# The output projection of six chunks in split fp32r with a transposed output, in a retention and mixture-of-experts kernel

## The chip, the cores and the metric

The kernel runs on one core of one Trainium2 chip. The metric is the device time of one execution in microseconds. In the views, PE is TensorE, PEld its weight load, DVE is VectorE, ACT is ScalarE, POOL is GpSimd and SP is SyncE, which issues the plain DMAs.

## The reference, cut to what matters

The input x has 2 batches of 1024 tokens with 128 features. A retention layer is followed by a layer of 8 experts of which each token uses one.

```python
x = x + attn(layernorm(x))
x = x + moe(layernorm(x))
# attn, H = 8 heads, D = 64, V = 128, 1024 tokens
q, k, v, g = xn @ Wq.T, xn @ Wk.T, xn @ Wv.T, xn @ Wg.T      # q, k rotated
scores = (q @ k.T) * D ** -0.5 * decay                       # causal
o = scores @ v                                               # per head
o = (o - mean(o)) * rsqrt(var(o) + EPS) * gn_weight + gn_bias
out = (o * silu(g)) @ Wo.T                                   # (tokens, 1024) @ (1024, 128)
# moe: assign = argmax(x @ centroids.T); then LayerNorm, W1, relu, W2, residual of that expert
```

The change touches `(o * silu(g)) @ Wo.T`, called the output projection here.

## The kernel before

The 1024 tokens of each batch are cut into 8 chunks of 128 (n = 0 to 7), and both batches (b = 0, 1) are handled in the same step. Every engine runs its own function `step(n, ...)` for n = 0 to 6 and then `last_step()` for n = 7. Engines are held together by semaphores only, and each executes its instructions in the order written. Step n does the retention of chunk n, the projections of chunk n + 1, the normalisation of chunk n + 2's input, the output projection and residual of chunk n - 1, and the sending of the rows of chunk n - 2 to an expert's bucket in DRAM. Flags `prev` and `prev2` leave the parts for n - 1 and n - 2 out of the first steps: step 0 has neither, step 1 has no rows to send.

The order on TensorE (`step`, from line 838 on) is: scores, `turn_z(n - 1)` (transposes of the normalised heads, line 750), `project_qk(n + 1)` (line 686 to 688), `retain(n, 0)` (lines 806 and 811), `project_g(n + 1)`, `retain(n, 1)`, `project_out(n - 1)` (line 792), `update_state(n, 0)` and `update_state(n, 1)` (line 820), `turn_x2(n - 1)` (line 828), `project_v(n + 1)`, `logits(n - 1)`, `x_turn(n + 2)` (line 693), `turn_qk(n + 1)` (line 758). The projections q, k, v and g already use the split form `split3`: a value is held as a rounded fp32r part (hi) and the rest (lo), and hi·hi, hi·lo and lo·hi are summed in PSUM. `project_out` multiplies plain fp32.

The order on ScalarE is: `weigh_heads(n - 1, 0..3)` (line 549, scale and bias of the transposed heads into `yT`), `open_gate(n + 1)` (silu into `sg`, line 542), `normalise_x(n + 2)` (line 519), `normalise_heads(n, 0)` (line 530, eight heads of batch 0 into `z`), `normalise_heads(n, 1)` for four heads, `copy_x2` (line 555), the other four heads, `copy_v`, `x_high`, `copy_logits`, `copy_qk` (line 569).

The order on GpSimd is: `gate` 0 and 1 (`yT` times `sg`, line 380), `rotate(n + 1, 0..3)` (sum of the two halves of a rotated q or k, line 374), `gate` 2 and 3, `to_bucket` (two indirect DMAs, line 398), `rstd_heads(n, 0)` and `rstd_heads(n, 1)` (a power and a product, lines 364 and 369), `rstd_tokens(n - 1)` (line 364), `add_rows(n - 1)` (line 413). GpSimd's and ScalarE's steps 2 to 5 are in a loop.

VectorE masks the scores, multiplies for the rotation (lines 1069 and 1072; the second product goes to one of two `rot_sin` buffers), takes the statistics of the heads (lines 1078 and 1046 to 1051, 1081), adds the residual (`add_residual`, line 1168), takes the token statistics, adds the state (line 1103), copies v, and chooses the experts (lines 1139 to 1146).

`normalise_heads(n, b)` waits for `rstd_heads(n, b)`. `turn_x2(n - 1)` waits for the residual and for batch 0's normalised heads, since it writes into a bank that these are read from:

```python
if prev:
    pe.wait_ge(z_done, 2 * n + 1)
    turn_x2(n - 1, bankU[0][0])
```

SyncE loads inputs, and then fills the DRAM buckets with ones from the tile `fill` (8 DMAs of 2112 KB, one of 924 KB); after the second fill it issues the experts' weights `w1`, `w2` (2048 KB each), `b1` and `b2_rep`.

Of the kernel before, what the change touches and what calls it, by code (L numbers as in the profile page):

```python
# [11 lines left out]
ALU = mybir.AluOpType  # L12
# [82 lines left out]
def preln_retention_moe_kernel(nc, x_in, wqkvg_in, wo_in, gn_in, cen_in, lng_in, lnb_in,  # L95
                               w1_in, b1_in, w2_in, b2_in, const_in, out):
    ctx = ExitStack()
    with ctx:
# [10 lines left out]
        w_raw = sb("w_raw", [P, 3072])  # L109
# [10 lines left out]
        b2_rep = sb("b2_rep", [P, E * HID])  # L120
# [7 lines left out]
        rot_sin = sb("rot_sin", [P, 2, 512])  # L128
# [6 lines left out]
        yT = sb("yT", [P, H, B * P])  # L135
# [4 lines left out]
        fill = sb("fill", [P, 2 * ROW])  # L140
# [46 lines left out]
        erow = w_raw[:, 0:LOADS * ROW].rearrange("p (r n) -> p r n", r=LOADS)  # L187
# [14 lines left out]
        early_h_bank = [bankU[0][1], bankU[1][0]]  # L202

# [40 lines left out]
        zT_mm, za_done, y_done, y_dve = sem("zT_mm"), sem("za_done"), sem("y_done"), sem("y_dve")  # L244
        wo_mm, x2_done = sem("wo_mm"), sem("x2_done")
# [28 lines left out]
        def _(sp):  # L274

            def load_experts():

                sp.dma_start(w1[:, :], w1_in).then_inc(w1_in_sem, 16)
                sp.dma_start(w2[:, :, :, :], w2_in).then_inc(w2_in_sem, 16)
                sp.dma_start(b1[:, :], b1_in).then_inc(b_in[0], 16)  # L280
                sp.dma_start(b2_rep[:, :], b2_in.partition_broadcast(P)).then_inc(b_in[1], 16)
# [65 lines left out]
        def _(pool):  # L347
# [23 lines left out]
            def rotate(n, i):  # L371

                pool.wait_ge(rot_mul, 4 * n + i + 1)
                pool.tensor_tensor(rotated(n, i), rotated(n, i), rot_sin[:, i % 2, :], ALU.add).then_inc(rot_add, 1)  # L374
# [107 lines left out]
            links = 2  # L482
            base = chain["n"]
            with pool.Fori(2, NC - 2) as n:
                chain.update(base=(n - 2) * links + base, n=0)
                step(n, True, True)
                assert chain["n"] == links, chain["n"]
            chain.update(base=(NC - 4) * links + base, n=0)
            step(NC - 2, True, True)
# [22 lines left out]
        def _(act):  # L512
# [58 lines left out]
            def step(n, prev, next2):  # L571
                if prev:
                    for j in range(4):
                        weigh_heads(n - 1, j)
                open_gate(n + 1, prev)
# [9 lines left out]
                if prev:  # L585
# [66 lines left out]
            step(0, False, True)  # L652
            step(1, True, True)
# [29 lines left out]
        def _(pe):  # L683
# [111 lines left out]

            def retain(n, b, prev):
# [40 lines left out]
            def step(n, odd, prev2, prev, next2):  # L837
# [128 lines left out]
            pe.wait_ge(wo_in_sem, 16)  # L966
# [67 lines left out]
        def _(eng):  # L1034
# [23 lines left out]
            def rotate(n, i):  # L1058
# [11 lines left out]
                if i >= 2:  # L1070
                    eng.wait_ge(rot_add, 4 * n + i - 1)
                eng.tensor_tensor(rot_sin[:, i % 2, :].rearrange("p (h s d) -> p h s d", h=H, s=2), src[:, :, ::-1, :], sin,  # L1072
# [92 lines left out]
            def add_residual(n):  # L1165
# [3 lines left out]
                                  bankA[:, 0:B * HID].rearrange("p (b d) -> p b d", b=B), ALU.add).then_inc(x2_done, 1)  # L1169
# [27 lines left out]
            def step(n, prev2, prev, next2):  # L1197
# [7 lines left out]
                if prev:  # L1205
                    add_residual(n - 1)
# [52 lines left out]
            def last_step():  # L1259
# [8 lines left out]
                add_residual(n - 1)  # L1268
# [171 lines left out]
```

## Time and profile before

| | before |
|---|---|
| median of 3 runs | 295.5 us (293.6 to 295.66) |
| profiled execution | 295.25 us |
| its span, first to last instruction | 293.4 us |
| busy PE, PEld | 266.9 us (91%), 245.9 us (84%) |
| busy DVE, ACT, POOL | 225.4 us (77%), 161.5 us (55%), 168.8 us (58%) |
| mean granted TensorE clock | 0.983 of full speed |
| bytes moved by DMA | 39.53 MB |

The busy shares are sums over the whole span. The profiled execution lies 0.25 us below the median and has 1.85 us outside its span. A busy PE is modelled from overlapping matmuls, so the distance from one group's start to the next group's start says more than the busy time.

### The profile page before, as it was taken

The numbers are of one execution on the slowest core, as the hardware profiler recorded it, in microseconds if no ns is written. First come the engines' busy times: TensorE is split into PE (matmuls) and PEld (weight loads), VectorE is DVE, ScalarE is ACT, GpSimd is POOL, SyncE is SP. The second block draws the span as 40 slices with busy tenths as digits, with TensorE's granted clock in tenths as the row PEclk, the third lists the DMA queues.
The fourth block names the chain that finished last, engine by engine and source line by source line (L and its number), as shares of the span: only waits on it lengthen the run. The fifth ranks groups of instructions, "written<-read, shape, count | busy, mean of one in ns | idle before, by whom it ended". The sixth has DMA issues, their size and how long they took to land. (4 is left out here: it accounts for less than half of the span.)

```text
span 293.4 us, 7294 instructions
## 1 busy us (share of the span) xinstructions
PE 266.9 (91%) x2349; PEld 245.9 (84%) x2349; DVE 225.4 (77%) x798; ACT 161.5 (55%) x389; POOL 168.8 (58%) x173
## 2 busy tenths in 40 slices
PE   0999989999997999999999999999995789899990
PEld 0868868999996999889988989998895779799990
DVE  3599888787887697779678887978786665799980
ACT  3751575477337734971685477329616536566630
POOL 3476626851977098439727970984175556355552
PEclk9999999999999999999999999999998799999997
DMA  6999999999950001000100000010075211553100
GB/s 179 336 343 365 407 429 383 384 385 384 384 177 18 2 2 37 2 0 0 37 0 0 18 18 1 2 38 2 0 243 174 74 39 64 148 146 94 52 21 0
DMA packets 20797, 39.53 MB, mean 135 GB/s; under 512 B 2449, under 2 KB 8724, under 8 KB 20384
## 3 DMA queue, kind: packets, MB, share of 16 engines
q1 hardware_dynamic: 19264, 35.95, 35.7%
q0 software_dynamic: 1504, 3.22, 3.2%
q8 instruction: 15, 0.25, 0.4%
q14 instruction: 14, 0.11, 0.1%
HBM read 17.70 MB, written 21.92 MB: 135 GB/s over the span
## 5 line engine op out<-in xcount | busy, mean ns | idle before, releaser
L380 POOL TENSOR_TENSOR yT<-yT,sg 128x512 f32<-128x512 f32 x27 | 34.7, 1306 | 51.3 <-ACT yT L549 42.9
L530 ACT ACTIVATE z<-bankU,small 128x128 f32<-128x128 f32 x124 | 45.5, 485 | 27.0 <-POOL small L369 27.0
L364 POOL TENSOR_TENSOR small<-small,half_row 128x8 f32<-128x8 f32 (+3 forms) x27 | 38.4, 1422 | 24.1 <-DVE small L1295 9.3
L549 ACT ACTIVATE yT<-bankU,gn 128x256 f32<-128x256 f32 x64 | 30.0, 575 | 14.0 <-PE bankU L750 14.0
L1078 DVE BATCH_NORM_STATS2 st_u<-bankU 128x6 f32<-128x128 f32 x128 | 26.9, 281 | 7.6 <-PE bankU L811 7.5
L811 PE MATMUL bankU<-v_sb,prob 128*128 128x128 f32 x256 | 32.6, 281 | 0.0
L811 PEld LDWEIGHTS bankU<-v_sb,prob 128*128 128x128 f32 x256 | 29.9, 191 | 1.8
L493 POOL DMA_INDIRECT out<-sg,w_raw x18 | 17.5, 970 | 18.8 <-DVE sg L1397 18.5
L792 PE MATMUL bankA<-wo,yT 128*128 128x128 f32 x224 | 26.2, 275 | 0.0
L792 PEld LDWEIGHTS bankA<-wo,yT 128*128 128x128 f32 x224 | 25.6, 192 | 0.0
L542 ACT ACTIVATE sg<-bankD 128x512 f32<-128x512 f32 (+1 forms) x8 | 4.8, 597 | 33.1 <-PE bankD L688 33.1
L374 POOL TENSOR_TENSOR rot_q<-rot_q,rot_sin 128x512 f32<-128x512 f32 x16 | 20.5, 1284 | 2.9 <-DVE rot_sin L1072 2.9
L1385 DVE TENSOR_SCALAR sg<-bankU,b_cur 128x128 f32<-128x128 f32 x72 | 20.3, 343 | 1.4 <-PE bankU L999 0.7
L398 POOL DMA_INDIRECT bucket<-rows,to_row x16 | 16.4, 1024 | 7.8 <-issue 5.5
L374 POOL TENSOR_TENSOR rot_k<-rot_k,rot_sin 128x512 f32<-128x512 f32 (+1 forms) x16 | 20.6, 1287 | 0.0
L750 PE MATMUL bankU<-cst,z 128*128 128x128 f32 x128 | 17.6, 295 | 2.7 <-ACT z L530 2.7
L999 PE MATMUL bankU<-sg,qkT 128*128 128x128 f32 x144 | 19.0, 275 | 0.0
L1018 PE MATMUL bankU<-v_sb,sg 128*128 128x128 f32 x144 | 18.9, 275 | 0.0
L750 PEld LDWEIGHTS bankU<-cst,z 128*128 128x128 f32 x128 | 15.4, 151 | 3.6 <-ACT z L530 2.8
L668 ACT ACTIVATE qkT<-w 128x512 f32 x18 | 11.3, 629 | 12.3 <-PE bankU L999 10.2
L999 PEld LDWEIGHTS bankU<-sg,qkT 128*128 128x128 f32 x144 | 17.5, 192 | 0.0
L1018 PEld LDWEIGHTS bankU<-v_sb,sg 128*128 128x128 f32 x144 | 17.4, 192 | 0.0
(245 smaller groups left out, 758.8 us busy)
## 6 DMA issues: line engine op xcount, KB each, us to landing
bucket<-fill SPq DMA_DIRECT2D x8, 2112.0 KB, 21.4
w<-in_w SPq DMA_DIRECT2D x2, 2048.0 KB, 22.3
w_raw<-bucket SPq DMA_DIRECT2D x23, 132.0 KB, 2.1
cst<-in_w SPq DMA_DIRECT2D x10, 256.0 KB, 3.7
cst<-in_constants SPq DMA_DIRECT2D x1, 1536.0 KB, 10.9
w_raw<-in_wqkvg SPq DMA_DIRECT2D x2, 512.0 KB, 7.1
bucket<-fill SPq DMA_DIRECT2D x1, 924.0 KB, 17.9
x_all<-in_x SPq DMA_DIRECT2D x2, 384.0 KB, 8.5
```

The lines of the kernel that those rows point to most:

```text
L364: return pool.tensor_tensor(out_ap, in_ap, half_row[:, 0:in_ap.shape[1]], ALU.pow)
L374: pool.tensor_tensor(rotated(n, i), rotated(n, i), rot_sin[:, i % 2, :], ALU.add).then_inc(rot_add, 1)
L380: pool.tensor_tensor(y, y, sg[:, ds(n % 2, 1), 2 * j:2 * j + 2, :].rearrange("p a h n -> p (a h n)"), ALU.mult).then_inc(y_done, 1)
L530: a = act.activation(z[:, b, h * V:(h + 1) * V], bankU[b][h % 2][:, (h // 2) * V:(h // 2 + 1) * V], ACT.Identity, scale=rs_u[:, b, h:h + 1 ...
L549: a = act.activation(yT[:, h, :], bankU[j // 2][j % 2][:, (h % 2) * 256:(h % 2) * 256 + 256], ACT.Identity, scale=gn[:, 0, h:h + 1], bias= ...
L750: mm = pe.transpose(bankU[j // 2][j % 2][:, c:c + P], z[:, b, h * V:(h + 1) * V], ident)
L792: mm = pe.matmul(bankA[:, b * HID:(b + 1) * HID], yT[:, h, b * P:(b + 1) * P], wo[:, h, :], start=(h == 0), stop=(h == H - 1))
L811: mm = pe.matmul(bankU[b][par][:, p * V:(p + 1) * V], prob[:, b, par, p * P:(p + 1) * P], v_sb[:, b, h * V:(h + 1) * V], start=not prev, s ...
L999: mm = pe.matmul(bankU[0][k % 2][:, c * P:(c + 1) * P], w1_cur[:, k % 2, c * P:(c + 1) * P], exT[:, k % 2, :], start=True, stop=True)
L1018: mm = pe.matmul(bankU[1][k % 2][:, 0:HID], hidT[:, k % 2, c, :], w2_cur[:, k % RING, c * HID:(c + 1) * HID], start=(c == 0), stop=(c == F ...
L1078: ins = eng.bn_stats(st_u[:, b, h, :], bankU[b][h % 2][:, (h // 2) * V:(h // 2 + 1) * V])
L1385: ins = eng.tensor_scalar(hidT[:, k % 2, c, :], bankU[0][k % 2][:, c * P:(c + 1) * P], b1_cur[:, k % RING, c:c + 1], 0.0, ALU.add, ALU.max)
```

## The change

Chunks 0 to 5 get a new output projection. `wo` is split once, between steps 0 and 1: ScalarE rounds it to `wo_hi` and GpSimd subtracts to get `wo_lo`. In each step with `prev`, GpSimd first does four `gate` products, ScalarE rounds each result into `yT_hi` (`y_high`), and GpSimd subtracts in four instructions (`y_low`). TensorE multiplies weights as the stationary operand against both batches at once (24 matmuls of 256 columns); the result is output-feature by token, so ScalarE copies it out (`copy_out`, behind batch 0's heads in its order) and TensorE transposes it back (`turn_out`, between the two `update_state`). GpSimd's four `rotate` move behind the two indirect DMAs and between its powers, with four `rot_sin` buffers for two and without VectorE's wait. `yT_hi` and `wo_hi` take the place of `w_raw`, `yT_lo` that of `yT`, `wo_lo` that of `b2_rep`; `fill` lies in `w1`. SyncE waits for all fills, then loads the experts' weights, and `b2_rep` after the sixth split projection. GpSimd's loop is written out. Chunk 6 and chunk 7 keep the fp32 projection.

```diff
@@ sync
             for n in range(NC):
-                if n == 2:
-                    load_experts()
                 sp.dma_start(blocks[:, :, n, :], ...).then_inc(fill_in[n], 16)
...
+            for n in range(NC):
+                sp.wait_ge(fill_in[n], 32 if n == NC - 1 else 16)
+            load_experts()
+            sp.wait_ge(outT_mm, NC - 2)
+            sp.dma_start(b2_rep[:, :], b2_in.partition_broadcast(P)).then_inc(b_in[1], 16)
@@ gpsimd
+            def y_low(n, j):
+                pool.wait_ge(y_hi_done, 4 * n + j + 1)
+                heads = slice(2 * j, 2 * j + 2)
+                pool.tensor_tensor(yT_lo[:, heads, :], yT[:, heads, :], yT_hi[:, heads, :].bitcast(F32),
+                                   ALU.subtract).then_inc(y_lo_done, 1)
             def step(n, prev2, prev):
                 if prev:
-                    gate(n - 1, 0)
-                    gate(n - 1, 1)
-                for i in range(4):
-                    rotate(n + 1, i)
-                if prev:
-                    gate(n - 1, 2)
-                    if prev2:
-                        rows_ready(n - 2)
-                    gate(n - 1, 3)
+                    for j in range(4):
+                        gate(n - 1, j)
+                    for j in range(4):
+                        y_low(n - 1, j)
                 if prev2:
+                    rows_ready(n - 2)
                     to_bucket()
                 rstd_heads(n, 0)
+                rotate(n + 1, 0)
                 rstd_heads(n, 1)
+                rotate(n + 1, 1)
                 if prev:
                     rstd_tokens(n - 1)
+                rotate(n + 1, 2)
+                rotate(n + 1, 3)
+                if prev:
                     add_rows(n - 1, prev2)
...
             step(0, False, False)
+            pool.wait_ge(wo_hi_done, 1)
+            pool.tensor_tensor(wo_lo[:, :, :], wo[:, :, :], wo_hi[:, :, :].bitcast(F32), ALU.subtract).then_inc(wo_lo_done, 1)
             step(1, False, True)
@@ scalar
+            def y_high(n, j):
+                act.wait_ge(y_done, 4 * n + j + 1)
+                heads = slice(2 * j, 2 * j + 2)
+                act.activation(yT_hi[:, heads, :], yT[:, heads, :], ACT.Copy).then_inc(y_hi_done, 1)
+            def copy_out(n):
+                act.wait_ge(outT_mm, n + 1)
+                act.activation(x2T[:, :, :].rearrange("p b t -> p (b t)"), bankA[:, 0:B * P], ACT.Copy).then_inc(outT_done, 1)
...
                     for j in range(4):
                         weigh_heads(n - 1, j)
+                    for j in range(4):
+                        y_high(n - 1, j)
...
                 normalise_heads(n, 0, range(H)).then_inc(z_done, 1)
...
-                normalise_heads(n, 1, range(HP))
+                if prev:
+                    copy_out(n - 1)
+                normalise_heads(n, 1, range(H)).then_inc(z_done, 1)
                 if prev:
                     copy_x2(n - 1, bankU[0][0])
-                normalise_heads(n, 1, range(HP, H)).then_inc(z_done, 1)
...
             step(0, False, True)
+            act.wait_ge(wo_in_sem, 16)
+            act.wait_ge(v_lo_done, 1)
+            act.activation(wo_hi[:, :, :], wo[:, :, :], ACT.Copy).then_inc(wo_hi_done, 1)
+            act.wait_ge(w_lo_done, 3)
             step(1, True, True)
@@ tensor
+            def project_out_split(n):
+                pe.wait_ge(y_lo_done, 4 * n + 4)
+                o = bankA[:, 0:B * P]
+                for h in range(H):
+                    pe.matmul(o, wo_hi[:, h, :], yT_hi[:, h, :], start=(h == 0), stop=False)
+                    pe.matmul(o, wo_lo[:, h, :], yT_hi[:, h, :], start=False, stop=False)
+                    mm = pe.matmul(o, wo_hi[:, h, :], yT_lo[:, h, :], start=False, stop=(h == H - 1))
+                mm.then_inc(outT_mm, 1)
+            def turn_out(n):
+                pe.wait_ge(outT_done, n + 1)
+                for b in range(B):
+                    mm = pe.transpose(bankA[:, (B + b) * P:(B + b + 1) * P], x2T[:, b, :], ident)
+                mm.then_inc(wo_mm, 1)
...
                     pe.wait_ge(sg_done, 4 * n + 8)
-                    project_out(n - 1)
+                    project_out_split(n - 1)
                 update_state(n, 0, odd)
+                if prev:
+                    turn_out(n - 1)
                 update_state(n, 1, odd)
...
-            pe.wait_ge(wo_in_sem, 16)
+            pe.wait_ge(wo_lo_done, 1)
             pe.wait_ge(cen_done, 1)
             step(1, 1, False, True, True)
@@ vector
-                if i >= 2:
-                    eng.wait_ge(rot_add, 4 * n + i - 1)
-                eng.tensor_tensor(rot_sin[:, i % 2, :]...
+                eng.tensor_tensor(rot_sin[:, i, :]...
...
-                    add_residual(n - 1)
+                    add_residual(n - 1, B * P)
```

## Rows read from the trace of the kernel before

**Rows 1.** Windows by step: stretch, length, PE busy, clock, DMA share, GB/s.
```profile
69.40:98.60 29.20, 27.12 (x256) 24.90 (x256) 22.44 (x76) 16.48 (x41) 17.79 (x17) 1.00 0.56 197
125.30:152.20 26.90, 26.75 (x251) 24.65 (x250) 21.68 (x74) 16.12 (x40) 17.63 (x17) 1.00 0.03 10
```

**Rows 2.** Timeline of TensorE in step 4: start, duration, line, tiles, idle before.
```profile
127.32 1.97 PE L750 MATMUL bankU<-cst,z 128*128 128x128 f32 x16
...
135.04 0.36 PE L686 MATMUL bankD<-xT_hi,w_hi 128*128 128x256 f32 x1
...
137.73 0.28 PE L688 MATMUL bankA<-xT_hi,w_lo 128*128 128x256 f32 x1
...
140.92 3.74 PE L792 MATMUL bankA<-wo,yT 128*128 128x128 f32 x32
144.58 1.09 PE L820 MATMUL bankB<-v_sb,rot_k 128*64 128x128 f32 x16
145.51 1.04 PE L820 MATMUL bankC<-v_sb,rot_k 128*64 128x128 f32 x16
146.70 0.44 PE L828 MATMUL bankU<-cst,x 128*128 128x128 f32 x2
```

**Rows 3.** Timeline of ScalarE in step 4.
```profile
143.75 4.29 ACT L530 ACTIVATE z<-bankU,small 128x128 f32<-128x128 f32 x12 [2.54 <-POOL small L369]
147.87 0.45 ACT L555 ACTIVATE x2T<-bankU 128x256 f32<-128x256 f32 x1
```

**Rows 4.** Timeline of GpSimd in step 4.
```profile
129.27 2.57 POOL L380 TENSOR_TENSOR yT<-yT,sg 128x512 f32<-128x512 f32 x2 [6.87 <-ACT yT L549]
131.78 1.29 POOL L374 TENSOR_TENSOR rot_q<-rot_q,rot_sin 128x512 f32<-128x512 f32 x1
...
139.40 1.06 POOL L398 DMA_INDIRECT bucket<-rows,to_row  x1 [0.15 <-issue]
...
141.75 1.68 POOL L364 TENSOR_TENSOR small<-small,half_row 128x8 f32<-128x8 f32 x1
143.51 0.21 POOL L369 TENSOR_TENSOR small<-small 128x8 f32<-128x8 f32 x1
...
146.89 1.01 POOL L364 TENSOR_TENSOR small<-small,half_row 128x4 f32<-128x4 f32 x1 [1.04 <-DVE small L1163]
```

**Rows 5.** Timeline of VectorE in step 4.
```profile
137.98 1.30 DVE L1047 TENSOR_TENSOR small<-st_u 128x8 f32<-128x8 f32 x1
...
144.80 0.42 DVE L1168 TENSOR_TENSOR x<-x_all,bankA 128x256 f32<-128x256 f32 x1 [0.95 <-PE bankA L792]
...
146.72 0.68 DVE L1103 TENSOR_TENSOR state<-bankB,state 128x512 f32<-128x512 f32 x1
```

**Rows 6.** The operations nearest to the split of wo, by line.
```profile
L474 POOL TENSOR_TENSOR w_lo<-w_raw,w_hi x1: 2386/2386/2386, 12.4 to 12.4; 128x1024 fp32r<-128x1024 f32 x1
...
L638 ACT ACTIVATE w_hi<-w_raw 128x1024 fp32r<-128x1024 f32 x2 | 2.1, 1052 | 1.9 <-DMA w_raw<-in_wqkvg 1.9
```

**Rows 7.** Timelines of GpSimd, TensorE and ScalarE where step 0 ends.
```profile
37.13 1.64 POOL L364 TENSOR_TENSOR small<-small,half_row 128x8 f32<-128x8 f32 x1 [1.71 <-DVE small L1081]
...
40.79 0.63 PE L758 MATMUL bankC<-cst,rot_k 128*128 128x128 f32 x4
...
42.62 0.34 PE L775 MATMUL bankA<-qkT 64*128 64x128 f32 x1 [1.07 <-DVE centred L1326]
...
43.12 0.65 ACT L569 ACTIVATE qkT<-bankC 128x512 f32<-128x512 f32 x1
```

**Rows 8.** Timelines of GpSimd and TensorE in step 2.
```profile
85.35 1.18 POOL L398 DMA_INDIRECT bucket<-rows,to_row  x1 [1.79 <-issue]
...
92.81 0.44 PE L828 MATMUL bankU<-cst,x 128*128 128x128 f32 x2 [2.08 <-ACT z L530]
```

**Rows 9.** Windows of TensorE alone in the last step: length, busy, clock, DMA share, GB/s.
```profile
222.50:225.20 2.70, 0.04 (x1) 1.00 0.40 151
225.20:228.60 3.40, 3.37 (x17) 0.50 0.33 80
```

More of the change, by code:

```diff
@@ L108, in preln_retention_moe_kernel @@
         x_all = sb("x_all", [P, B, NC, HID])
-        w_raw = sb("w_raw", [P, 3072])
         w_hi = sb("w_hi", [P, 3072], F32R)
@@ L119, in preln_retention_moe_kernel @@
         w2 = sb("w2", [P, E, FC, HID])
-        b2_rep = sb("b2_rep", [P, E * HID])
         b1 = sb("b1", [P, E * FC])
@@ L127, in preln_retention_moe_kernel @@
         rot_k = sb("rot_k", [P, 2, B, 512])
-        rot_sin = sb("rot_sin", [P, 2, 512])
+        rot_sin = sb("rot_sin", [P, 4, 512])
         v_sb = sb("v_sb", [P, B, H * V])
@@ L134, in preln_retention_moe_kernel @@
         sg = sb("sg", [P, 2, H, B * P])
-        yT = sb("yT", [P, H, B * P])
         x2 = sb("x2", [P, B, HID])
@@ L139, in preln_retention_moe_kernel @@
         rows = sb("rows", [P, B, ROW])
-        fill = sb("fill", [P, 2 * ROW])
+        fill = w1[:, 0:2 * ROW]
         logit = sb("logit", [P, B, E])
@@ L186, in preln_retention_moe_kernel @@
         sgf = sg[:, :, :, :].rearrange("p a h n -> p (a h n)")
-        erow = w_raw[:, 0:LOADS * ROW].rearrange("p (r n) -> p r n", r=LOADS)
         eout = sgf[:, 1024:1536].rearrange("p (r n) -> p r n", r=RING)
@@ L202, in preln_retention_moe_kernel @@
         early_h_bank = [bankU[0][1], bankU[1][0]]
+        with nc.sbuf_tensor("w_raw", [P, 3072], F32) as w_raw, nc.sbuf_tensor("yT", [P, H, B * P], F32) as yT, \
+                nc.sbuf_tensor("b2_rep", [P, E * HID], F32) as b2_rep:
+            pass
+        erow = w_raw[:, 0:LOADS * ROW].rearrange("p (r n) -> p r n", r=LOADS)
+        yT_hi = sb("yT_hi", [P, H, B * P], F32R)
+        wo_hi = sb("wo_hi", [P, H, HID], F32R)
+        yT_lo = sb("yT_lo", [P, H, B * P], F32R)
+        wo_lo = sb("wo_lo", [P, H, HID], F32R)
         ident = cst[:, C_ID]
@@ L244, in preln_retention_moe_kernel @@
         zT_mm, za_done, y_done, y_dve = sem("zT_mm"), sem("za_done"), sem("y_done"), sem("y_dve")
+        wo_hi_done, wo_lo_done, y_hi_done, y_lo_done, outT_mm, outT_done = (
+            sem(n) for n in ("wo_hi_done", "wo_lo_done", "y_hi_done", "y_lo_done", "outT_mm", "outT_done"))
         wo_mm, x2_done = sem("wo_mm"), sem("x2_done")
@@ L280, in load_experts @@
                 sp.dma_start(b1[:, :], b1_in).then_inc(b_in[0], 16)
-                sp.dma_start(b2_rep[:, :], b2_in.partition_broadcast(P)).then_inc(b_in[1], 16)
             def load_keys_table(n0, n1, done):
@@ L373, in rotate @@
                 pool.wait_ge(rot_mul, 4 * n + i + 1)
-                pool.tensor_tensor(rotated(n, i), rotated(n, i), rot_sin[:, i % 2, :], ALU.add).then_inc(rot_add, 1)
+                pool.tensor_tensor(rotated(n, i), rotated(n, i), rot_sin[:, i, :], ALU.add).then_inc(rot_add, 1)
             def gate(n, j):
@@ L481, in _ @@
                 pool.wait_ge(fill_in[n], 16)
[L482 to L485, printed above, removed]
+            for n in range(2, NC - 1):
                 step(n, True, True)
-                assert chain["n"] == links, chain["n"]
-            chain.update(base=(NC - 4) * links + base, n=0)
-            step(NC - 2, True, True)
             last_step()
@@ L1069, in rotate @@
                 eng.tensor_tensor(dst, src, cos, ALU.mult)
-                if i >= 2:
-                    eng.wait_ge(rot_add, 4 * n + i - 1)
-                eng.tensor_tensor(rot_sin[:, i % 2, :].rearrange("p (h s d) -> p h s d", h=H, s=2), src[:, :, ::-1, :], sin,
+                eng.tensor_tensor(rot_sin[:, i, :].rearrange("p (h s d) -> p h s d", h=H, s=2), src[:, :, ::-1, :], sin,
                                   ALU.mult).then_inc(rot_mul, 1)
@@ L1163, in token_stats, with add_residual @@
                 eng.tensor_scalar(ve_z[:, B:2 * B], tmp_z[1], (1.0 + EPS) / P, EPS * EPS, ALU.mult, ALU.add).then_inc(z_var, 1)
-            def add_residual(n):
+            def add_residual(n, at):
                 eng.wait_ge(wo_mm, n + 1)
                 eng.tensor_tensor(x2[:, :, :], x_all[:, :, ds(n, 1), :].rearrange("p b a d -> p b (a d)"),
-                                  bankA[:, 0:B * HID].rearrange("p (b d) -> p b d", b=B), ALU.add).then_inc(x2_done, 1)
+                                  bankA[:, at:at + B * HID].rearrange("p (b d) -> p b d", b=B), ALU.add).then_inc(x2_done, 1)
             def add_last_residual(n):
@@ L1267, in last_step @@
                 head_stats(n, 1)
-                add_residual(n - 1)
+                add_residual(n - 1, 0)
                 token_stats(n - 1)
```

1 line of the change is left out of this document (removed).

## The prediction

> **What bounds the kernel now.** I read the windows by step first. A steady step lasts 26.9 us, of which TensorE is busy 26.75 at full clock [rows 1]: in the steps TensorE is the bound, and there are five of this kind (2 to 6). Step 2 alone lasts 29.2 [rows 1]. Then I read TensorE's timeline of step 4 for what each stage takes and what it waits for, and found that a second bound lies within a few tenths of the first: `turn_x2` starts at 146.70 [rows 2], and batch 0's eight normalised heads, for which it waits, run on ScalarE from 143.75, one every (147.87 - 143.75) / 12 = 0.343 us [rows 3], so the eighth starts at 146.15 and the bank is free at about 146.65. Followed back, ScalarE had waited 2.54 us for GpSimd's power and product [rows 3], which end at 143.72 [rows 4]; GpSimd had come to them after eight tensor operations and two indirect DMAs (129.27 to 141.75, [rows 4]); and the first of these waited 6.87 us for ScalarE's `yT`, which comes out of `turn_z`, started at 127.32 [rows 2]. So one chain, `turn_z` - `yT` - eight GpSimd operations - two DMAs - power - eight heads, closes on TensorE in every step with no slack. Step 2 shows what it does when it is later: the first indirect DMA there had 1.79 us idle before it, TensorE stood 2.08 us at `turn_x2`, and the step grew by 29.2 - 26.9 = 2.3 us [rows 1, 8].
>
> **The change, part by part.** TensorE's own work. The fp32 projection takes 144.58 - 140.92 = 3.66 us [rows 2]. 24 split matmuls of 256 columns are what `project_g` has: 137.73 - 135.04 plus one more is 2.8 us. Two transposes add 0.2 (`turn_z`'s sixteen take 1.97). The work falls by 3.66 - 2.8 - 0.2 = 0.65 us a step, 3.9 us over six steps. That is worth something only where TensorE sets the pace at that place.
>
> GpSimd's chain. Before the DMAs stood four gates and four rotated sums, now four gates and four `y_low`. All are 128x512 with two SBUF inputs, at about 1.25 us: (139.40 - 129.27) / 8 [rows 4]. `w_lo`, a subtraction into fp32r of twice the width, took 2.386 [rows 6], so 1.2 for this width. The power for batch 0 therefore comes at the same point of the step. Nothing is gained there, and `y_low` ends at about 139.3, 1.6 us ahead of where TensorE wants it (140.92), so that this wait costs nothing. `y_high` (four copies of some 0.6) lies in ScalarE's idle time after `yT`; if it were three times as slow it would delay `y_low`.
>
> The new wait. `copy_out` stands in ScalarE's queue behind batch 0's eight heads, so it starts at 143.75 + 8 x 0.343 = 146.5 and ends 0.45 later [rows 3], at 146.95, no matter how early the split projection is done. TensorE reaches `turn_out` at 140.92 + 2.8 + 0.93 = 144.65 and stands there 2.3 us. Behind it in TensorE's queue are 0.2 of `turn_out`, then `update_state(n, 1)`, 1.0 [rows 2], which before was done ahead of this wait, and then `turn_x2` at 146.95 + 0.2 + 1.0 = 148.15, against 146.70: 1.5 us later. The 0.65 us saved lies ahead of the wait and is lost in it.
>
> What is late next. VectorE's residual starts at about 146.95 + 0.44 = 147.4, when two transposes have left the array [rows 2]. From its start to the start of the state's addition is 146.72 - 144.80 = 1.92, and that takes 0.68 [rows 5], so bank B is free at 150.0; `project_v` wants it two of its four banks later, at 148.15 + 0.2 + 1.4 = 149.75 (six matmuls of 512 columns at twice the 0.117 of `project_g`'s), some 0.3 us early. A step grows by 1.5 + 0.3 = 1.8 us (bounds 1.2, if latencies overlap, and 2.4). The moved sums: batch 1's power comes one sum later, at about 145.0, and the second sum ends at 148.2. GpSimd then waits for the token statistics (147.4 + 1.92 + about 0.2), its power takes 1.01 [rows 4], and the third and fourth sum run from 150.5 to 153.0. `turn_qk` wants the last for the last 0.5 us of the step: 152.2 + 1.8 - 0.5 = 153.5 [rows 1]. Covered with half a microsecond; were they 1 us later, the step would be 0.5 longer. Five steps, 9.0 us (6 to 12). In step 1 no rows are sent, and GpSimd's powers come 141.75 - 139.40 = 2.35 us earlier than in a steady step, which covers 1.8: 0 (to 0.5).
>
> A rule weighed. VectorE's operation on eight numbers took 1.30 us while GpSimd multiplied [rows 5]. The Trainium skill (GPSIMD Engine Reference, Key points) says that GpSimd contends with VectorE instructions that have two SBUF inputs, and the trace agrees. By it the second rotated sum could hold up the token statistics; GpSimd ends that sum at about 148.2 and their sums begin a little later, so the sum would change by 0.3 a step at most.
>
> Between step 0 and step 1. TensorE now waits for `wo_lo` before step 1. GpSimd's sums of chunk 1 come after the powers: the first fits into the 1.71 us of idle, the others start at 37.13 + 1.64 + 0.21 = 39.0 and end 3 x 1.25 later, 42.75 [rows 4, 7]. TensorE turns the last group in 0.63 (43.3), ScalarE copies it in 0.65 (43.9) [rows 7] and only then rounds `wo`, 1.05 (44.9), and GpSimd subtracts, 2.39 (47.3) [rows 6]. Step 1 begins at 47.35 where it began at 42.62 [rows 7]: 4.7 us. Bounds: 2.6, if the rounding is hidden and only the sums and the subtraction count, and 5.5.
>
> Transfers. The fills lose the experts' weights between them and end sooner; the weights are needed only after the last step: 0. On SyncE's queue `b2_rep` now waits for the sixth split projection, and behind it only loads that wait for the plan of the last step: 0. The rot_sin wait taken from VectorE and the written-out loop: 0, as VectorE is not on the chain. The 1.79 us before the first indirect DMA [rows 8] has no releaser in the trace. With the first use it stays (0); if it comes from the transfers it goes, which is the bound of -2.3 us.
>
> The clock. After 2.70 us with TensorE idle, the granted clock was 0.50, that is 1.2 GHz, for the next 3.40 us [rows 9], while after 2.08 us of idle in step 2 it stayed at 1.00 [rows 1, 8]. A fall costs half of 3.4, 1.7 us. The new idle time at the start of step 1 is about 3.9 us: a fall. In step 2 it is 2.3 + 2.1 = 4.4: a fall. In steps 3 to 6 it is 2.3, nearer to 2.08 than to 2.70: none, and up to four falls, 6.8 us, as the bound. The Trainium skill (TensorE: Matmul & The Clock Gate, What's actually happening) calls the throttled level the default that activity releases; by that, each new idle stretch is a risk.
>
> The sum: 4.7 (start) + 1.7 (clock) + 0 (step 1) + 9.0 (steps 2 to 6) + 1.7 (clock in step 2) = 17.1 us. Against the profiled execution's own 295.25 (span 293.4 and 1.85 around it) that is 312.4; the median of the runs is 0.25 higher. I say 312.
>
> **Rivals.** First, the clock falls in steps 3 to 6 as well: 2 to 4 times 1.7 more, 315.5 to 319. For it: 2.3 lies between the two rows. Against: in steps without it TensorE is otherwise full.
>
> Second, the clock never falls, or the idle before the first scatter goes with the earlier end of the fills: 312.4 - 3.4 = 309, with both 306.7. For it: the start of step 1 is a single gap; against: it is longer than the one that did fall.
>
> Third, faster: the wait at `turn_out` isn't there. Its place is ScalarE's queue; it would need the heads of batch 0 some 2.3 us sooner, which is the point from which it decides. Then the 3.9 us of TensorE's work come off and step 2's 2.3: with `wo`'s split hidden too, 295.25 - 6.2 = 289. Against it: nothing of what stands ahead of the power got shorter, as the eight operations are still eight.
>
> Fourth, no difference: the wait is absent or small, but the start costs its 4.7 against the 3.9 saved: 296. It needs the same as the third.
>
> **How the numbers follow.** The forecast's own case 0.50, the first rival 0.18, the second 0.24, the third 0.03, the fourth 0.05. The range from 304.5 to 318 holds the forecast's case with its bounds (steps 6 to 12 us, start 2.6 to 5.5), most of the first and of the second. About 1% is what a measurement of this kernel can tell from no change: faster 0.03, within 1% 0.05, slower 0.92.
>
> **What would show it.** In the changed trace: `turn_out` on TensorE with some 2.3 us of idle released by ScalarE's copy in steps 3 to 6 and about 0 in step 1; steps of 28.7 us; step 1's first score at about 47.3 behind GpSimd's `wo_lo`; a clock of 0.5 after that and in step 2; `y_low` done before TensorE's split projection is due; VectorE's wait for `rot_add` gone at no gain. The prediction is wrong if `copy_out` runs before 146 on step 4's scale, or if GpSimd's eight operations end sooner than 10 us after the first.

## The result: 27 us slower, and the forecast range missed

The changed kernel takes 321.6 us (median of 4 runs, 320.07 to 324.31) against 294.55 for the kernel before (292.65 to 295.66, one more run counted in). The ratio is 1.094, with a 95% interval of 1.084 to 1.104. Each ratio in this document is taken from the faster executions of the two kernels, so for one kernel below, whose executions scatter, it is less than the medians give. I forecast 312 (304.5 to 318): the sign was right, and the size, at 17 us, fell 10 us short. The profiled execution of the changed kernel took 321.89 us, with a span of 320.1, which is 26.7 us longer than the span before.

The length of each step, from the start of its first score to that of the next, taken from TensorE's timeline:

| step | 0 | 1 | 2 | 3 | 4 | 5 | 6 | rest |
|---|---|---|---|---|---|---|---|---|
| before | 20.4 | 26.9 | 28.9 | 27.0 | 26.9 | 26.9 | 26.6 | 87.6 |
| after | 25.8 | 30.8 | 30.8 | 30.5 | 30.5 | 30.5 | 30.5 | 88.5 |
| forecast | 25.1 | 26.9, and 1.7 for the clock | 30.7, and 1.7 for the clock | 28.8 | 28.7 | 28.7 | 28.4 | 87.6 |

Part 1 and the clock line of part 2 of the changed kernel's page say where to look: every engine is busy for longer (TensorE's weight load, PEld, apart), VectorE by 16.6 us although it was given nothing to do.

```profile
PE 271.8 (85%) x2313; PEld 243.4 (76%) x2313; DVE 242.0 (76%) x798; ACT 181.4 (57%) x420; POOL 201.6 (63%) x198
PEclk9999998999999999999999999999999959999998
```

ScalarE and GpSimd have the new copies and subtractions. VectorE has the same 798 instructions, so some of them must last longer. The answer for one line names them (count; shortest, median and longest duration in ns; first and last start):

```profile
L1230 DVE TENSOR_SCALAR z<-x,small x16: 341/1303/1316, 73.4 to 267.7; 128x128 f32<-128x128 f32 x16
```

The same line in the kernel before, 1184, has a median of 344 ns. This is `normalise_tokens`, two instructions a step with one tensor input, in SBUF. It makes 11.6 of the 16.6 us (16.6 busy against 5.0); most of the rest are statistics on eight numbers, as line 1099 (7.2 against 2.7), some of which now take 1.3 us too. The timelines of GpSimd, VectorE and TensorE in step 4 of the changed kernel (start, duration, line, idle before) show what stands beside it and behind it:

```profile
164.26 1.02 POOL L373 TENSOR_TENSOR small<-small,half_row 128x4 f32<-128x4 f32 x1 [1.23 <-DVE small L1209]
165.25 1.29 POOL L383 TENSOR_TENSOR rot_q<-rot_q,rot_sin 128x512 f32<-128x512 f32 x1
166.50 1.27 POOL L383 TENSOR_TENSOR rot_k<-rot_k,rot_sin 128x512 f32<-128x512 f32 x1
...
165.31 2.54 DVE L1230 TENSOR_SCALAR z<-x,small 128x128 f32<-128x128 f32 x2
167.77 0.68 DVE L1157 COPY v_sb<-bankA 128x512 f32<-128x512 f32 x1
...
168.50 0.66 PE L788 MATMUL bankA<-cst,rot_q 128*128 128x128 f32 x4 [1.40 <-DVE v_sb L1157]
```

The two normalisations end with GpSimd's third and fourth rotated sum, to 0.1 us. The copy of v, which needs nothing of either, stands behind them in VectorE's queue, and TensorE's `turn_qk` needs the bank that it empties: 1.40 us of idle. That wait isn't in my forecast.

What is in the forecast looks like this, on ScalarE and TensorE in the same step:

```profile
158.35 2.90 ACT L543 ACTIVATE z<-bankU,small 128x128 f32<-128x128 f32 x8 [3.99 <-POOL small L378]
161.11 0.42 ACT L575 ACTIVATE x2T<-bankA 128x256 f32<-128x256 f32 x1
...
155.63 0.37 PE L830 MATMUL bankA<-yT_hi,wo_hi 128*128 128x256 f32 x1
...
158.68 1.09 PE L866 MATMUL bankB<-v_sb,rot_k 128*64 128x128 f32 x16
161.58 0.44 PE L839 MATMUL bankA<-cst,x2T 128*128 128x128 f32 x2 [1.80 <-ACT x2T L575]
161.94 1.09 PE L866 MATMUL bankC<-v_sb,rot_k 128*64 128x128 f32 x16
162.97 0.44 PE L874 MATMUL bankU<-cst,x 128*128 128x128 f32 x2
```

The copy (line 575) runs behind eight heads, TensorE stands 1.8 us at `turn_out` (line 839), and `turn_x2` (line 874) starts 162.97 - 158.35 = 4.62 us after the first head, where it was 146.70 - 143.75 = 2.95 before [rows 2, 3]: 1.7 later, forecast 1.5. The starts also price TensorE's own work. The split projection takes 158.68 - 155.63 = 3.05 us and the turn back 161.94 - 161.58 = 0.36, against 3.66 for the old projection. So 0.25 us a step is saved, and not the forecast 0.65.

At the start, GpSimd's and TensorE's timelines:

```profile
45.57 2.34 POOL L497 TENSOR_TENSOR wo_lo<-wo,wo_hi 128x1024 fp32r<-128x1024 f32 x1 [2.37 <-ACT wo_hi L681]
...
47.97 0.58 PE L805 MATMUL bankA<-qkT 64*128 64x128 f32 x1 [3.92 <-POOL wo_lo L497]
```

Step 1 begins at 47.97, forecast 47.35, and after 3.92 us of idle the clock is at its lower level of 1.2 GHz, as the window shows (length; busy time and count of PE, PEld, DVE, ACT, POOL; clock; DMA share; GB/s):

```profile
47.60:51.00 3.40, 3.03 (x28) 3.04 (x30) 0.86 (x2) 0.00 (x0) 0.31 (x1) 0.50 1.05 387
```

### The profile page after: what moved, and what is told of

It is laid out like the page before. It is cut to its first block and busy times, and to the rows that moved or that the text cites. A ratio compares the mean times of both kernels' runs of the same rounds, so it can differ in the third digit from the quotient of the medians.

```text
span 320.1 us, 7195 instructions
## 1 busy us (share of the span) xinstructions
PE 271.8 (85%) x2313; PEld 243.4 (76%) x2313; DVE 242.0 (76%) x798; ACT 181.4 (57%) x420; POOL 201.6 (63%) x198
## 5 line engine op out<-in xcount | busy, mean ns | idle before, releaser
L373 POOL TENSOR_TENSOR small<-small,half_row 128x8 f32<-128x8 f32 (+3 forms) x27 | 39.5, 1464 | 33.1 <-DVE small L1127 13.2
L1124 DVE BATCH_NORM_STATS2 st_u<-bankU 128x6 f32<-128x128 f32 x128 | 26.9, 283 | 8.4 <-PE bankU L857 8.3
L396 POOL TENSOR_TENSOR yT_lo<-yT,yT_hi 128x512 fp32r<-128x512 f32 x24 | 30.1, 1286 | 0.0
L1431 DVE TENSOR_SCALAR sg<-bankU,b_cur 128x128 f32<-128x128 f32 x72 | 20.4, 345 | 1.3 <-PE bankU L1047 0.7
L383 POOL TENSOR_TENSOR rot_k<-rot_k,rot_sin 128x512 f32<-128x512 f32 x16 | 20.4, 1273 | 0.0
L780 PE MATMUL bankU<-cst,z 128*128 128x128 f32 x128 | 15.9, 277 | 2.7 <-ACT z L543 2.7
L1066 PEld LDWEIGHTS bankU<-v_sb,sg 128*128 128x128 f32 x144 | 17.4, 192 | 0.0
L570 ACT ACTIVATE yT_hi<-yT 128x512 fp32r<-128x512 f32 x24 | 14.7, 648 | 4.5 <-POOL yT L389 3.8
L1230 DVE TENSOR_SCALAR z<-x,small 128x128 f32<-128x128 f32 x16 | 16.6, 1080 | 0.0
L780 PEld LDWEIGHTS bankU<-cst,z 128*128 128x128 f32 x128 | 13.8, 140 | 3.6 <-ACT z L543 2.8
## 6 DMA issues: line engine op xcount, KB each, us to landing
cst<-in_constants SPq DMA_DIRECT2D x1, 1536.0 KB, 10.2
```

Source lines behind the costliest of these rows:

```text
L373: return pool.tensor_tensor(out_ap, in_ap, half_row[:, 0:in_ap.shape[1]], ALU.pow)
L396: pool.tensor_tensor(yT_lo[:, heads, :], yT[:, heads, :], yT_hi[:, heads, :].bitcast(F32), ALU.subtract).then_inc(y_lo_done, 1)
L780: mm = pe.transpose(bankU[j // 2][j % 2][:, c:c + P], z[:, b, h * V:(h + 1) * V], ident)
L1066: mm = pe.matmul(bankU[1][k % 2][:, 0:HID], hidT[:, k % 2, c, :], w2_cur[:, k % RING, c * HID:(c + 1) * HID], start=(c == 0), stop=(c == F ...
L1124: ins = eng.bn_stats(st_u[:, b, h, :], bankU[b][h % 2][:, (h // 2) * V:(h // 2 + 1) * V])
L1431: ins = eng.tensor_scalar(hidT[:, k % 2, c, :], bankU[0][k % 2][:, c * P:(c + 1) * P], b1_cur[:, k % RING, c:c + 1], 0.0, ALU.add, ALU.max)
```

## The experiments

Theory 1 grew out of this trace: the added time is a start (the split of `wo`, the moved sums), a turn back behind the heads, and v copies behind a VectorE instruction that GpSimd's sums hold up. The rivals are that GpSimd's load or its long chain sets the step whatever is done elsewhere, or that the moved sums cost in some other way.

**The v copies first.** One reordering on VectorE, in the changed kernel.

```diff
-                if prev:
-                    normalise_tokens(n - 1)
                 copy_v(n + 1, 0, v_low_done)
                 copy_v(n + 1, 1, v_low_done)
+                if prev:
+                    normalise_tokens(n - 1)
```

> The changed kernel, with VectorE's two v copies ahead of its token normalisation. Theory 1 (VectorE's queue): a steady step of the changed kernel lasts 30.5 us, of which about 1.5 are TensorE's wait for the v copies; these stand behind two token normalisations of 1.3 us instead of 0.34, held up by GpSimd's third and fourth rotated sum. With the copies ahead, a step is 29.0 to 29.3 us and the whole 312 to 314 (321.6 before this edit), while the normalisation itself still shows 1.3 us in part. Rival (GpSimd's chain sets the step, the VectorE wait is only slack): no difference, 320 to 323.

Measured: 313.1 us, ratio to before 1.065 (1.057 to 1.074), 8.5 us less than the changed kernel. Theory 1 said 312 to 314; the rival said no difference and falls. VectorE's timeline, and windows of two whole steps and of a stretch of low clock:

```profile
132.62 0.68 DVE L1157 COPY v_sb<-bankA 128x512 f32<-128x512 f32 x1
133.22 0.68 DVE L1157 COPY v_sb<-bankD 128x512 f32<-128x512 f32 x1
133.81 1.64 DVE L1230 TENSOR_SCALAR z<-x,small 128x128 f32<-128x128 f32 x2
...
107.35:136.12 28.77, 26.96 (x245) 24.13 (x244) 22.91 (x69) 19.25 (x45) 22.49 (x21) 1.00 0.03 11
136.12:166.16 30.04, 28.24 (x245) 25.46 (x244) 24.74 (x79) 19.24 (x45) 22.89 (x22) 0.94 0.02 9
158.20:161.60 3.40, 3.40 (x22) 2.78 (x21) 3.04 (x13) 2.91 (x9) 2.17 (x3) 0.51 0.00 0
```

The normalisation is still held up in part (1.64 for two), with nothing behind it that TensorE needs. Where the clock stayed up, a step lasts 28.77 us, which is what I had forecast for the changed kernel. In steps 2, 4 and 5 the clock fell for about 3.4 us, and these last 30.0 to 30.2; step 1 has a low clock from its start (its mean is 0.91) and lasts 29.7; steps 3 and 6 have no fall. So a fall costs 1.25 us a step here, and the v copies cost 30.53 - 28.77 = 1.75.

**The sums after the rows.** GpSimd's third and fourth sum go behind `add_rows`, which waits for the normalisation.

```diff
-                rotate(n + 1, 2)
-                rotate(n + 1, 3)
                 if prev:
                     add_rows(n - 1, prev2)
+                rotate(n + 1, 2)
+                rotate(n + 1, 3)
```

> The changed kernel, with GpSimd's third and fourth rotated sum behind the adding of rows. Theory (the two engines contend): VectorE's token normalisation falls from 1.3 to about 0.35 us, since no sum runs beside it; TensorE then waits for the sums instead of the v copies, a step is 30.0 to 30.4, whole 318 to 321. Rival (the 1.3 us come from something else, as the write of z2 or the order of the tiles in memory): the normalisation stays at 1.3 us and the step grows to 31.5 or more, whole 326 or more.

Measured: 316.35 us, ratio 1.078 (1.071 to 1.084), steps of 30.0. The total is below both ranges, and the line that decides came out as Theory 1 has it:

```profile
L1230 DVE TENSOR_SCALAR z<-x,small x16: 335/344/478, 73.4 to 264.1; 128x128 f32<-128x128 f32 x16
```

With no sum beside it, the same instruction on the same tiles takes 344 ns again. Neither the tiles' places nor the write explains 1.3 us; GpSimd's sums do. Two windows of this run, steps 2 and 3, show something else: the one without and the one with a fall of the clock are equally long.

```profile
77.86:107.89 30.03, 27.36 (x246) 24.08 (x245) 23.27 (x74) 19.41 (x44) 22.71 (x21) 1.00 0.34 139
107.89:137.94 30.05, 28.25 (x245) 25.35 (x244) 24.29 (x74) 19.14 (x44) 22.65 (x21) 0.94 0.03 10
```

Without the fall TensorE waits for GpSimd's moved sums at `turn_qk`, the last of these waits being 0.57 us; with it, it reaches them later and waits for none. Where another engine sets the length of the step, a fall of TensorE's clock can cost nothing.

**The copy out after two heads.** On ScalarE, in the changed kernel.

```diff
-                normalise_heads(n, 0, range(H)).then_inc(z_done, 1)
...
+                    normalise_heads(n, 0, range(2))
+                    copy_out(n - 1)
+                    normalise_heads(n, 0, range(2, H)).then_inc(z_done, 1)
```

> The changed kernel, with ScalarE's copy of the transposed output after two of batch 0's heads instead of after eight. Theory 1: the turn back on TensorE starts 2 us sooner, its wait falls from 2.6 us to about 0.5, turn_x2 then waits for the heads and starts 1.3 us sooner, and so a step is some 1.2 us shorter: whole 313 to 315. Rival (what comes after is bound by VectorE and the v copies alone, behind GpSimd's sums): 319 to 322.

Measured: 319.1 us, ratio 1.088 (1.081 to 1.096); steps 3 to 5 last 29.68. My expectation missed; the result lies in the rival's range. TensorE's timeline in step 4:

```profile
157.43 0.44 PE L841 MATMUL bankA<-cst,x2T 128*128 128x128 f32 x2
157.79 1.09 PE L868 MATMUL bankC<-v_sb,rot_k 128*64 128x128 f32 x16
159.29 0.44 PE L876 MATMUL bankU<-cst,x 128*128 128x128 f32 x2 [0.41 <-ACT z L543]
161.70 0.50 PE L718 MATMUL bankB<-w_hi,xT_hi 128*128 128x512 f32 x1 [0.58 <-DVE state L1151]
...
165.38 0.66 PE L790 MATMUL bankA<-cst,rot_q 128*128 128x128 f32 x4 [1.41 <-DVE v_sb L1159]
```

The wait at the turn back is gone, `turn_x2` waits 0.41 for the heads, the state's bank is 0.58 late, and the v copies still cost 1.41. A wait taken away upstream was partly handed on: 0.85 us a step instead of 1.2. Step 1 even grew from 30.8 to 31.5, with a mean clock of 0.92 against 0.95.

**The split of wo ahead of step 0.**

```diff
@@ scalar
+            act.activation(wo_hi[:, :, :], wo[:, :, :], ACT.Copy).then_inc(wo_hi_done, 1)
             step(0, False, True)
@@ gpsimd
+            pool.tensor_tensor(wo_lo[:, :, :], wo[:, :, :], wo_hi[:, :, :].bitcast(F32), ALU.subtract).then_inc(wo_lo_done, 1)
             step(0, False, False)
```

> The changed kernel, with the split of wo ahead of step 0 on ScalarE and GpSimd, where GpSimd stands idle for 8.2 us. Theory 1: step 0 goes back from 25.8 to 20.5 to 21.5 us (the moved sums may keep 1 us), and the clock does not fall at the start of step 1, worth 0.3 to 1.7 more: whole 314.5 to 317. Rival (wo arrives late and holds up step 0 instead, or the moved sums alone make the 5.4 us): 319 to 323.

Measured: 317.8 us, ratio 1.080 (1.071 to 1.089), just above the range. Step 0 lasts 22.3 instead of 25.8. So of the 5.4 us added to step 0, 3.5 are the split and 1.9 the moved sums. Step 1 still had the low clock (from 43.3 to 46.7) and lasted 30.6, so what I had expected from the clock did not come. In this trace the clock fell in step 2 as well (0.53 from 98.2 to 101.6), and the step lasted 30.76, as in the changed kernel, where it did not fall: TensorE's wait for the v copy, which comes behind, took the fall up.

**A longer projection.** Eight more matmuls in each split projection, overwritten by the real ones.

```diff
+                for h in range(H):
+                    pe.matmul(o, wo_hi[:, h, :], yT_hi[:, h, :], start=True, stop=True)
                 for h in range(H):
                     pe.matmul(o, wo_hi[:, h, :], yT_hi[:, h, :], start=(h == 0), stop=False)
```

> The changed kernel, with eight more matmuls of 256 columns in each split projection, whose results are overwritten: 0.94 us more work of TensorE a step, ahead of its wait for the copy. Theory 1 (the wait swallows whatever the projection saves or costs): no difference to the changed kernel, 320.5 to 322.5, with the wait 0.9 us shorter. Rival (TensorE's own work still counts): 6 x 0.94 more, 326 to 328.

Measured: 323.1 us, ratio 1.101 (1.095 to 1.106), against 1.094 (1.084 to 1.104) without them; the median is 0.6 above my range. In its trace the steps are those of the changed kernel to 0.04 us (30.79, 30.75, 30.55, 30.53, 30.54, 30.49). In step 4 the wait at the turn back is 0.85 us instead of 1.80, as Theory 1 has it. So 0.94 us more of TensorE's work ahead of this wait adds nothing to a step, and what the change saved there gave nothing either.

**The three together**: v copies first, copy out after two heads, `wo` split early (the three diffs above).

> The changed kernel, with the v copies ahead of the token normalisation, the copy of the transposed output after two heads, and the split of wo ahead of step 0. Theory 1: the three costs are one behind the other, so that they add up once all are taken away: step 0 22.3, steps about 27.5, whole 299 to 303; fewer falls of the clock than the first edit alone had, as the idle stretches are shorter. Rival (GpSimd's load, 201 us busy, is a floor of its own near 29 us a step): 308 to 311.

Measured: 301.3 us, ratio 1.024 (1.017 to 1.030), inside the range. Step 0 lasts 22.1, step 1 27.4 and steps 2 to 5 27.9, with no fall of the clock in any step. GpSimd is busy 22.7 us of such a step, and it is no floor near 29. Together the three give back 20 us, more than the sum of each alone (8.5 + 2.5 + 3.8 = 14.8). By the traces the clock can make the difference of 5.5 us: with the first edit alone it cost 1.2 us in each of steps 2, 4 and 5, and step 1 was 2.3 us longer than here, with TensorE busy for 29.1 us instead of 26.8 at a clock of 0.91.

**The power ahead of the DMAs**, alone and with the three.

```diff
+                rstd_heads(n, 0)
                 if prev2:
                     rows_ready(n - 2)
                     to_bucket()
-                rstd_heads(n, 0)
                 rotate(n + 1, 0)
                 rstd_heads(n, 1)
```

> The changed kernel, with batch 0's power and product on GpSimd ahead of the two indirect DMAs instead of behind them. Theory 1 (one chain closes on TensorE's turn back: eight GpSimd operations, two DMAs, power, heads, copy): VectorE's variance is ready at 154.8 in the trace of the changed kernel and the power began at 156.3, so the heads and the turn back come 1.5 us sooner; GpSimd's later powers and sums come 1.3 sooner through the token statistics; steps 2 to 6 last 29.2 us, whole 314 to 316.5. Rival (the v copies behind the sums alone decide, and GpSimd is full): 320 to 322.

> The same with the power ahead of the indirect DMAs too. Theory 1: the chain is then about 1 us shorter than TensorE's own 26.2 to 26.9 us a step, and the kernel comes out at 293 to 298, level with the one before (294.7). Rival (the moved sums or the two engines' contention still hold a step at 28 us): 302 to 306.

Measured: 331.1 us, ratio 1.128 (1.121 to 1.134), and 311.6, ratio 1.060 (1.053 to 1.068). Both expectations are wrong, by some 15 us; the edit costs 10 us in either. ScalarE and TensorE in one step of the first:

```profile
163.21 2.90 ACT L543 ACTIVATE z<-bankU,small 128x128 f32<-128x128 f32 x8 [2.42 <-POOL small L378]
...
169.41 2.90 ACT L543 ACTIVATE z<-bankU,small 128x128 f32<-128x128 f32 x8 [3.01 <-POOL small L378]
172.16 0.42 ACT L579 ACTIVATE x2T<-bankU 128x256 f32<-128x256 f32 x1
...
172.64 0.61 PE L880 MATMUL bankU<-centred,x2T 128*128 128x8 f32 x4 [1.29 <-ACT x2T L579]
```

Batch 0's heads did come 1.6 us sooner. The two DMAs then stood ahead of the first sum and batch 1's power, and that came 1.1 us later (its product ends 19.1 us behind the first gate, against 18.0). Batch 1's heads waited 3.01 us, the copy of x2 stands behind them in ScalarE's queue, and TensorE waited for it at the logits. The granted clock over the whole fell to 0.932, from 0.980. These waits alone don't make the step longer: in the step shown TensorE is idle for 32.1 - 29.3 = 2.8 us, less than the 30.5 - 27.3 = 3.2 of the changed kernel, and is busy 2.0 us longer at a clock of 0.93. So what this step adds stands in the slower clock; that the waits at their new places made it fall is not shown. Step 2 is 3.9 us longer, with waits of 1.81 for the state and 2.11 at the logits. I had followed only the first of the two powers.

**The moved sums alone.** This is the kernel before, with its fp32 projection, and of the change only the sums between the powers, four `rot_sin` buffers, GpSimd's loop written out and the order of the transfers.

> The kernel before with its fp32 projection, and of the change only what concerns the sums and the transfers: the four rotated sums between GpSimd's powers, four buffers, GpSimd's loop written out, the experts' weights behind the fills. Theory 1: the token normalisation on VectorE goes from 0.34 to 1.3 us, the v copies come late, and a step grows by about 0.9 us; step 0 by 1.5; whole 299 to 303, so the moved sums cost some 6 us without any split projection. Rival (the late v copies come only from the turn back, which makes the residual 2.7 us later): no difference, 293 to 296.

Measured: 315.0 us (311.4 to 317.1), ratio 1.062 (1.055 to 1.069). That is 18 us by the ratio, far more than I expected, with no split projection in it at all. The profiled execution is the longest, 317.1 us at a mean clock of 0.947; the shortest, 311.4 us, had 0.968, and so fewer of the falls seen here. VectorE and TensorE in step 4, and windows of steps 1 and 4:

```profile
154.92 1.27 DVE L1041 TENSOR_TENSOR small<-small 128x2 f32<-128x2 f32 x1
...
158.14 2.54 DVE L1176 TENSOR_SCALAR z<-x,small 128x128 f32<-128x128 f32 x2
160.59 0.68 DVE L1103 COPY v_sb<-bankA 128x512 f32<-128x512 f32 x1
...
161.33 0.66 PE L752 MATMUL bankA<-cst,rot_q 128*128 128x128 f32 x4 [1.40 <-DVE v_sb L1103]
161.92 1.02 PE L752 MATMUL bankD<-cst,rot_k 128*128 128x128 f32 x4
...
44.01:72.96 28.95, 27.28 (x248) 24.22 (x248) 21.87 (x67) 16.22 (x39) 15.56 (x15) 1.00 1.05 378
133.89:164.58 30.69, 29.03 (x252) 26.04 (x251) 22.82 (x73) 17.04 (x39) 17.62 (x17) 0.94 0.02 9
```

The same wait of 1.40 us for the v copy is there, and now a token statistic takes 1.27 too. Step 1, with the clock up, lasts 28.95: 2.1 us more than before, and this part has nothing to do with the clock. In steps 2 to 6 the clock falls at each `turn_qk` (its groups start 0.85 apart instead of 0.44), and they last 30.3 to 30.7.

**The same with the v copies first.** The kernel of the last run with the first diff of this section.

> The kernel before with the moved sums (as in the run of the moved sums alone, 315.0 us, steps of 29.0 us where the clock held and 30.6 where it fell), and VectorE's two v copies ahead of its token normalisation. Theory 1 (what the moved sums cost comes through the v copies alone, in two parts, the wait and the fall of the clock that it sets off): steps of 27.0 to 27.4 us, no falls in the steps, whole 294 to 298. Rival (the moved sums cost by themselves, through the state's bank, the sums' own lateness or the clock): 303 or more.

Measured: 297.6 us, ratio 1.012 (1.007 to 1.017), inside Theory 1's range. The windows of two steps:

```profile
99.57:126.87 27.30, 27.08 (x251) 24.66 (x251) 22.18 (x74) 16.70 (x40) 17.65 (x18) 1.00 0.03 11
126.87:154.16 27.29, 27.06 (x251) 24.65 (x250) 22.15 (x74) 16.70 (x40) 17.62 (x18) 1.00 0.03 10
```

Step 1 is outside Theory 1's 27.0 to 27.4: it starts at the low clock and lasts 28.1 us, so one fall that I expected to be gone stayed. By the ratios, two copies moved ahead of two instructions give back 14.7 of the 18.3 us (17.4 of 20.7 by the medians), as wait and as clock. What the moved sums cost by themselves is then 0.4 us a step (0.5 against the written-out loop below) and 2 us in step 0; the total is eased by 1.5 us in step 2, whose old stall went with the loop.

**The transfers and GpSimd's loop.** Two edits of the kernel before: the experts' weights behind all fills, as in the change; and, apart from that, the loop `with pool.Fori(2, NC - 2)` replaced by a plain `for n in range(2, NC - 1): step(n, True, True)`.

> The kernel before, with only the order of SyncE's transfers changed: all fills, a wait for them, then the experts' weights. In the trace of before, GpSimd stood 1.79 us before its first indirect DMA and step 2 lasted 28.9 against 26.9 us; in the changed kernel that was gone. If the running fills cause it: step 2 is 27 us, whole 1.5 to 2 us shorter (ratio 0.993 to 0.995). If it is the first use on GpSimd: no difference.

> The kernel before, with GpSimd's loop over steps 2 to 5 written out and nothing else. In the kernel before, GpSimd stood 1.79 us before its first indirect DMA in step 2; in the changed kernel, whose loop is written out, 0.6 us or less, and the order of the fills made no difference. If the loop causes it: step 2 lasts 27 us instead of 28.9, whole 292.5 to 293.5. If not: 294 to 295, step 2 28.4 to 28.9.

Measured: 294.0 us, ratio 1.000 (0.996 to 1.004), and 292.9 us, ratio 0.997 (0.993 to 1.001). GpSimd's first indirect DMA in the one and in the other:

```profile
85.16 1.18 POOL L399 DMA_INDIRECT bucket<-rows,to_row  x1 [1.37 <-issue]
```

```profile
82.89 1.18 POOL L398 DMA_INDIRECT bucket<-rows,to_row  x1 [0.18 <-issue]
```

The order of the transfers leaves most of the idle time in place (1.37 of 1.79 us, step 2 at 28.4 us) and moves the total by nothing. With the loop written out it is gone: step 2 lasts 27.0 instead of 28.9, and steps 3 to 5 last 26.8 instead of 26.9. So the idle before the first scatter [rows 8] belongs to the loop. By the clock of the whole the gain is not clear of the runs' spread.

**Five edits.** To the three, these were added.

```diff
@@ vector
-                    token_stats(n - 1)
                 state_add(n, 0, prev)
+                if prev:
+                    token_stats(n - 1)
                 state_add(n, 1, prev)
@@ gpsimd
+                if not prev:
+                    for i in range(4):
+                        rotate(n + 1, i)
                 rstd_heads(n, 0)
...
+                    rotate(n + 1, 1)
+                    rotate(n + 1, 2)
                     rstd_tokens(n - 1)
+                    rotate(n + 1, 3)
```

> The three edits together (v copies first, copy out after two heads, wo split early), and two more: VectorE adds batch 0's state ahead of the token statistics, with GpSimd's third sum ahead of the token power; and step 0 has its sums ahead of the powers as before the change. With the three, TensorE still waited 0.56 us a step for the state and step 0 lasted 22.1 against 20.4 us. Theory 1: step 0 20.4 to 20.8, steps 27.2 to 27.5, whole 295 to 298. Rival (GpSimd is full and the sums come late): 301 to 304.

Measured: 303.6 us, ratio 1.031 (1.026 to 1.036). Step 0 came back to 20.6, as expected, but the steps grew from 27.9 to 28.8: batch 1's state, now alone behind the token statistics, made TensorE wait 1.39 us for bank C in `project_v`. The best version with the split projection, the one with three edits, stays 2.4% behind the kernel before.

## Why the prediction missed

- **The chain and the new wait: right.** `y_low` hid as forecast, the chain from the first gate to batch 0's first head kept its length (14.5 us in both traces), and the turn back stood behind the heads. With the v copies out of the way a step lasts 28.77 us, forecast 28.7.
- **TensorE's saving worth nothing: right**, shown by the longer projection. Its size was wrong, 0.25 us a step for 0.65, which for the same reason cost nothing.
- **The moved sums, "covered with half a microsecond": wrong, and this is the step that failed.** I asked when the sums would be ready for `turn_qk`, and they were in time. I did not ask what they would stand beside. I also weighed the Trainium skill's rule against the token statistics alone and priced it at 0.3 us a step. The measured price is 1.75 us a step: VectorE's normalisation goes from 0.344 to 1.303 us, twice. Over steps 2 to 6, with 1.49 in step 1, that is 10.2 us, and the forecast was 10 short; the other misses below nearly cancel. The instruction has only one SBUF tensor input, so the row that I had read, an instruction with two [rows 5], did not stand for it. The rule has both cases: the Trainium skill (GPSIMD Engine Reference, Key points) names VectorE instructions in a two-port mode as well as those with two SBUF inputs. The traces agree with it as to the effect; no run here shows the mode itself.
- **The clock: mis-sized and misplaced.** I gave a fall 1.7 us. Measured are 1.25 (28.8 to 30.0), about 1.7 (30.6 or 30.7 against 28.95, which is another kind of step, without rows to send), 1.2 by which the first gate came later in the changed kernel's step 1, and nothing where a wait behind it took it up (30.03 and 30.05, 30.76 and 30.76). I tied it to one stretch of idle. The start fell as forecast. In step 2 it did not fall in the profiled execution, and the 4.4 us of idle on which that rested never arose (2.02 at the turn back); but with `wo` split early the same step, with a wait of 2.03, had a fall. With the v copies first, the same 1.80 us at `turn_out` stood in step 3, which had no fall, and in step 4, which had one, so a single gap's length doesn't tell.
- **Step 1: wrong.** I forecast 0 and it was 3.9 us. The turn back was nearly covered (TensorE waited 0.28 us), but the power waited 0.88 us for VectorE's variance, so the 2.35 us that I set against it were not all to be had. The v copy (1.49) was missed, the late bank of the state (0.42) too, and the fall of the clock (1.2) was forecast beside it. With the 0.28 these make 3.4 of the 3.9; the rest stays open.
- **Step 0: 5.4 against 4.7**, inside its bounds: 3.5 for the split and 1.9 for the sums.
- **The first scatter: kept at 1.8, and it went.** I put the loop written out at 0, and that was its cause. My window of step 2 was also 0.3 us too long: the stall had made the step 28.9, and not 29.2.

The 26.7 us of the two spans are then 5.4 in step 0, 3.9 in step 1, 16.5 in steps 2 to 6 and 0.9 behind them. In steps 3 to 5 the growth is 3.6 us each, of which the v copies make 1.75 and the turn back, with the late bank of the state, 1.85. Step 2 grew by only 1.9, since its old stall went.

## What to carry to other kernels

When work is moved on one engine, look up what stands beside it at its new place, not only when its result is due: an instruction elsewhere may be held up until the moved one ends, and what stands behind it in its queue is what costs. Work that many wait for goes ahead of an instruction that may be held up and for which nobody is in a hurry; here that order was worth 15 of 18 us. A saving on the busiest engine is worth nothing where a wait behind it ends no sooner for it, and a test that adds work at that place shows this for one run.

## What the runs showed of the hardware that I had not expected

VectorE's normalisation with a single input in SBUF and its output in SBUF takes 0.34 us alone and 1.30 beside GpSimd's 1.27 us sums, and two of them end with two sums. The copies out of PSUM took 0.68 us beside the same sums, and `bn_stats` kept its duration (283 ns a piece, 281 before).

TensorE's clock went from 2.4 to 1.2 GHz for 3.4 us in steps whose waits were 1.4 us and 0.3 us, with the moved sums alone, and stayed up in steps 2 to 6 of the changed kernel's profiled execution, which have waits of 1.8 and 1.4 us. Its other three executions had mean clocks of 0.951 to 0.972 against 0.980, so the falls differ between executions of one kernel, while their times differ little (321.3 us at 0.951, 321.9 at 0.980). What decides when the clock falls stays open; no run here was made for it.
